# A decoder on one core: softmax attentions whose parts pass through DRAM, and expert results fetched after the last store

## The chip, the cores and the metric

The kernel runs on one core of one Trainium2 chip. Its time is device microseconds from launch to end; smaller is better. PE is the matrix engine (PEld its weight loads), DVE the vector engine, ACT the scalar engine, POOL the GpSimd engine and SP the engine that issues most transfers. Each engine works through its own list of instructions in order and waits on semaphores that the others, or transfers, increment. A transfer (DMA) is issued by SP, ACT or POOL and moved by the core's 16 DMA engines. An indirect transfer, in which POOL fetches rows by a list of indices, is issued by POOL alone.

## The reference

Twelve blocks are applied one after the other to x, four sequences of 256 tokens with 256 features, each as `x = x + block(layernorm(x))`. Five of them are touched by the change: two softmax attentions and three blocks of experts. Cut to that:

```python
x = x + _L0_ffn_ref(_layernorm(x), ...)      # 16 experts, the best 6 per token
x = x + _L1_attn_ref(_layernorm(x), ...)     # 16 heads, causal, positions rotated
x = x + _L2_ffn_ref(_layernorm(x), ...)      # 8 experts, the best 2, and a shared one
x = x + _L3_xattn_ref(_layernorm(x), ctx)    # 32 heads of 8 features, keys from ctx
x = x + _L3_ffn_ref(_layernorm(x), ...)      # 64 experts, the best 4 per token

# softmax attention
scores = einsum('bhqk,bhsk->bhqs', q, k) / sqrt(dk)
out = einsum('bhqs,bhsv->bqhv', softmax(scores), v) @ wo
# experts
top_w, top_i = top_k(softmax(h @ gate_w.T), K)
y = sum over e of combine_weight[:, e] * (silu(h @ w_gate[e].T) * (h @ w_up[e].T)) @ w_down[e].T
```

Everything is float32.

## The kernel before, in words

The residual stream `resid` stays in SBUF as 8 tiles of 128 tokens by 256 features. Each of the twelve stages is a block of its own that begins when every engine has finished the one before. There is no scheduler: the order on each engine is the order of the code.

**Softmax attention** (stages `l1a_` and `l3x_`). Scores have to be near float32 accuracy while PE multiplies bf16. So each side (queries or keys, in two chunks of 128 features: four sides, numbered 0 to 3 in `order`) is split into three bf16 parts, high, middle and low: ACT makes high and middle (lines 1306, 1308), POOL makes low (line 1323), for the last side DVE does. In `l1a_` the order is q0, k0, q1, k1, in `l3x_` it is k0, k1, q0, q1. For one matmul per head, six groups of part rows have to stand below each other in the partitions of one head (`Q_PARTS` and `K_PARTS` say which part each group holds), so the parts are moved by transfers from `parts` (partition = feature and head) to `q_packed` and `k_packed` (partition = group and feature; head and token in the free dimension). Method `load` (line 1325) issues one transfer per group, six per side, each of 16 destination partitions in `l1a_` and 8 in `l3x_`. `sync` (line 1339) does this for all four sides for the first sequence as the parts are made, then again for the second sequence, then for the third and fourth: 72 transfers per attention, all on SP's queue.

Per head, PE makes natural scores (`natural`, lines 1411 and 1417) and DVE takes the negated row maxima (line 1539). After each block of 8 heads POOL splits these maxima in three parts, PE turns them (`negative`), DVE copies them (`neg_rows`, line 1545) and POOL sends them by a transfer of a few KB into three more rows of `q_packed` (line 1383). Only then can PE make the turned scores of that block (`turned`, lines 1433 and 1438), for which it waits on `neg_loaded`; ACT takes exponentials (line 1514), PE mixes the values. `turned` runs 16 heads behind `natural` on the same PE list, so when the maxima's transfer is late the whole pipeline stands. `natural` waits at head 0 and, in `l1a_`, at head 8 for the first sequence, and at the head that begins sequence 1 and 2 for the later transfers.

**Experts** (stages `l0f_`, `l2f_`, `l3f_`). Tokens are listed by expert in blocks of 128 slots: 56, 20 and 64 blocks run here. A loop of four blocks per turn runs on all engines: POOL fetches the rows of x for a block (line 877), PE turns them and multiplies with the weights that SP loads (lines 841, 982, 1001), ACT and DVE do the gating, ACT stores the block's results y into `y_rows` in DRAM (line 1036). Then each token's K results have to be fetched back: K * 8 indirect transfers of POOL (line 901), each 128 rows of 1 KB, added into `resid` by DVE (line 1185) with the token's weight. Before, these are ordered by choice: choice c of all 8 tiles, then choice c + 1. As choice 0 of a token is its expert with the lowest number, and slots are ordered by expert, its results stand in early blocks. The kernel computes for each choice the last block that holds any of its slots (`latest`, line 1124; `latest_rows`, line 960; `last_block`, line 1144), and POOL waits before choice c only for the stores up to that block (lines 893 to 895). The fetches go round a ring of 24 buffers (`BACKS`; 16 of them are the tiles of `h` and `hT`), so from the 25th on each also waits for the accumulation that frees its buffer (line 900).

## Time and profile before

| | us |
|---|---|
| median of 3 runs | 1905.1 (1902.43 to 1910.75) |
| profiled execution, its own time | 1902.78 |
| its span, first to last instruction | 1901.0 |
| PE busy | 1135.7 (60%) |
| DVE busy | 1110.8 (58%) |
| POOL busy | 613.8 (32%) |
| ACT busy | 473.6 (25%) |
| mean granted clock of PE | 0.812 of full speed |

No engine is busy for the whole span; what a change is worth has to be read stage by stage, from what is waited for. The five stages in question lie at 235 to 528 us (`l0f_`), 529 to 664 us (`l1a_`), 1215 to 1386 us (`l2f_`), 1435 to 1645 us (`l3x_`) and 1650 to 1896 us (`l3f_`) of the span. A row of a timeline starts with the start time and the duration in us. What stands in square brackets at its end is how long the engine had been idle before, and what released it.

### The profile page before, as it was taken

The numbers are of one execution on the slowest core, as the hardware profiler recorded it, in microseconds if no ns is written. First come the engines' busy times: TensorE is split into PE (matmuls) and PEld (weight loads), VectorE is DVE, ScalarE is ACT, GpSimd is POOL, SyncE is SP. The second block draws the span as 40 slices with busy tenths as digits, with TensorE's granted clock in tenths as the row PEclk, the third lists the DMA queues.
The fourth block names the chain that finished last, engine by engine and source line by source line (L and its number), as shares of the span: only waits on it lengthen the run. The fifth ranks groups of instructions, "written<-read, shape, count | busy, mean of one in ns | idle before, by whom it ended". The sixth has DMA issues, their size and how long they took to land. (4 is left out here: it accounts for less than half of the span.)

```text
span 1901.0 us, 22737 instructions
## 1 busy us (share of the span) xinstructions
PE 1135.7 (60%) x5644; PEld 714.5 (38%) x5644; DVE 1110.8 (58%) x1872; ACT 473.6 (25%) x881; POOL 613.8 (32%) x646
## 2 busy tenths in 40 slices
PE   5325556995175962552696704798667468648640
PEld 2201134773044720111354503576434124436530
DVE  5759974442554538998876694411457458464324
ACT  2143311221012543320211101332123246413210
POOL 0016613445531104652100082134313212125454
PEclk9669977997587976996798856899878589969985
DMA  6023328994207021421000011245301520188762
GB/s 214 1 92 133 132 67 254 314 314 121 77 21 113 4 71 47 151 89 66 1 0 1 1 14 31 90 122 155 94 14 27 71 38 3 49 266 258 223 182 85
DMA packets 139800, 190.28 MB, mean 100 GB/s; under 512 B 34800, under 2 KB 103554, under 8 KB 139084
## 3 DMA queue, kind: packets, MB, share of 16 engines
q1 hardware_dynamic: 106956, 139.76, 25.8%
q0 software_dynamic: 12608, 31.26, 5.9%
q10 hardware_dynamic: 20160, 18.36, 2.9%
q8 instruction: 35, 0.57, 0.1%
q14 instruction: 41, 0.34, 0.1%
HBM read 140.97 MB, written 35.45 MB: 93 GB/s over the span
## 5 line engine op out<-in xcount | busy, mean ns | idle before, releaser
L462 PE MATMUL psum<-l0s_conv_out,w_ident 128*128 128x512 f32 x128 | 65.0, 632 | 83.4 <-DVE l0s_conv_out L559 83.4
L1539 DVE TENSOR_REDUCE l3x_neg<-psum 128x2 f32<-128x512 f32 x128 | 80.9, 683 | 57.3 <-PE psum L1411 57.3
L462 PE MATMUL psum<-l1s_conv_out,w_ident 128*128 128x512 f32 x128 | 65.6, 638 | 81.2 <-DVE l1s_conv_out L559 81.2
L160 POOL TENSOR_SCALAR rstd<-moments 128x4 f32<-128x4 f32 x24 | 6.5, 269 | 320.9 <-DVE moments L143 320.9
L172 PE MATMUL psum<-w_ident,h 128*128 128x128 f32 x144 | 32.4, 418 | 120.1 <-DVE h L150 120.1
L1514 ACT ACTIVATE l3x_work<-psum 128x512 f32<-128x512 f32 x128 | 72.4, 599 | 83.2 <-PE psum L1433 82.9
L428 POOL TENSOR_TENSOR l1s_xpad<-l1s_du,l1s_bc 128x1024 f32<-128x1024 f32 x32 | 75.3, 2354 | 32.5 <-DVE psum L555 32.3
L428 POOL TENSOR_TENSOR l0s_xpad<-l0s_du,l0s_bc 128x1024 f32<-128x1024 f32 x32 | 75.2, 2352 | 32.6 <-DVE psum L555 32.4
L982 PE MATMUL psum<-l0f_w_in,l0f_xT 128*128 (+1 forms) x224 | 78.6, 474 | 11.4 <-issue 11.3
L982 PE MATMUL psum<-l3f_w_in,l3f_xT 128*128 (+1 forms) x256 | 59.4, 357 | 38.9 <-ACT l3f_xT L1025 18.9
L877 POOL DMA_INDIRECT l3f_x<-l3f_h_rows,l3f_token_now x64 | 61.5, 961 | 62.1 <-PE psum L973 51.3
L184 ACT ACTIVATE hT<-psum 128x512 f32<-128x512 f32 x40 | 21.7, 595 | 228.2 <-PE psum L172 188.2
L555 DVE TENSOR_TENSOR_SCAN psum<-psum,l0s_xpad 128x1024 f32<-128x1024 f32 x32 | 73.2, 2286 | 5.3 <-POOL l0s_xpad L428 5.3
L555 DVE TENSOR_TENSOR_SCAN psum<-psum,l1s_xpad 128x1024 f32<-128x1024 f32 x32 | 73.2, 2286 | 5.2 <-ACT psum L525 5.2
L172 PEld LDWEIGHTS psum<-w_ident,h 128*128 128x128 f32 x144 | 27.8, 217 | 125.7 <-DVE h L150 114.8
L877 POOL DMA_INDIRECT l0f_x<-l0f_h_rows,l0f_token_now x56 | 53.9, 963 | 65.0 <-PE psum L973 50.1
L1155 DVE COPY l0f_gatedT<-psum 88x256 f32<-88x256 f32 x56 | 23.6, 421 | 85.3 <-PE psum L991 54.8
L1155 DVE COPY l3f_gatedT<-psum 96x128 f32<-96x128 f32 x64 | 18.4, 287 | 93.9 <-issue 52.2
L462 PEld LDWEIGHTS psum<-l0s_conv_out,w_ident 128*128 128x128 f32 x128 | 22.2, 193 | 126.2 <-DVE l0s_conv_out L559 110.4
L462 PEld LDWEIGHTS psum<-l1s_conv_out,w_ident 128*128 128x128 f32 x128 | 22.5, 196 | 124.3 <-DVE l1s_conv_out L559 108.2
L982 PEld LDWEIGHTS psum<-l3f_w_in,l3f_xT 128*128 128x128 f32 x256 | 42.2, 198 | 49.5 <-issue 49.4
L1001 PE MATMUL psum<-l0f_w_down,l0f_gatedT 88*128 (+1 forms) x224 | 60.4, 394 | 0.0
(643 smaller groups left out, 3214.1 us busy)
## 6 DMA issues: line engine op xcount, KB each, us to landing
l0f_w_in<-in_l0f_w_in SPq DMA_DIRECT2D x56, 352.0 KB
l0s_bc<-l0s_scratch SPq DMA_DIRECT2D x16, 1024.0 KB, 5.2
l1s_bc<-l1s_scratch SPq DMA_DIRECT2D x16, 1024.0 KB, 5.2
l3f_w_in<-in_l3f_w_in SPq DMA_DIRECT2D x64, 192.0 KB
l0f_w_down<-in_l0f_w_down SPq DMA_DIRECT2D x56, 176.0 KB
l2f_w_in<-in_l2f_w_in SPq DMA_DIRECT2D x24, 352.0 KB
l3f_y_rows<-h SPq DMA_DIRECT2D x16, 512.0 KB, 7.2
l3f_y_rows<-l3f_y ACTq DMA_DIRECT2D x64, 128.0 KB
```

Of the source, the lines that this page charges most:

```text
L160: m.pool_order.link(pool, nc.gpsimd.tensor_scalar(m.rstd[:, 0, tiles], m.moments[:, tiles, 1], EPS, None, ALU.add))
L172: ins = nc.tensor.transpose(m.psum[:, at:at + P], m.h[:, t, k * P:(k + 1) * P], m.ident[:])
L184: nc.scalar.activation(m.hT[:, k, cols], m.pair(k)[:, cols], ACT.Copy).then_inc(m.hT_ready, 1)
L428: nc.gpsimd.tensor_tensor(drive[c], du[:, c, :], bc[s][:, 0, :], ALU.mult).then_inc(drive_ready, 1)
L462: ins = nc.tensor.matmul(m.pair(2 + c)[:, cols], lhsT=m.ident[:], rhs=rhs[:, cols], start=start, stop=stop, skip_group_check=True)
L555: nc.vector.tensor_tensor_scan(state[c], decay[c], drive[c], 0.0, ALU.mult, ALU.add).then_inc(scanned, 1)
L877: nc.gpsimd.indirect_dma_start(x[s][:], None, h_rows, bass.IndirectOffsetOnAxis(ap=token_now[s // 2][:, s % 2:s % 2 + 1], axis=0)).then_in ...
L982: ins = nc.tensor.matmul(in_ps[d % 2], lhsT=xT[d % 2][:, k, :], rhs=w_in[:, bass.ds(place(base + d), 1), k, :].rearrange("p o x -> p (o x) ...
L1001: ins = nc.tensor.matmul(y_ps[d % 2], lhsT=gatedT[d % 2][:, c, :], rhs=w_down[:, bass.ds(place(base + d), 1), c, :].rearrange("p o x -> p ...
L1155: nc.vector.tensor_copy(gatedT[d % 2][:], gT_ps[d % 2]).then_inc(gT_ready, 1)
L1514: nc.scalar.activation(self.prob[i % 8][:, 0:self.keys], self.bank(3 + i % 3)[:, 0:self.keys], ACT.Exp).then_inc(self.exp_done, 1)
L1539: ins = nc.vector.tensor_reduce(self.neg[k % 2][:, :, hl], bank[:, 0:self.keys].rearrange("p (q k) -> p q k", q=self.maxima), AX_X, ALU.ma ...
```

## The change

Two things are changed.

In the attentions each part of a side is stored, as soon as it is made, into a DRAM tensor `scratch` (12 transfers of 128 partitions by 2 KB per attention). Once the three parts of a side are stored, the side is loaded from there into the packed layout by three transfers instead of six per span: groups 0 to 2 (three parts), groups 3 and 4 (two parts), group 5 (one part); `Q_PARTS` and `K_PARTS` are permuted so that the groups of each transfer are contiguous in the scratch. Sides 0 and 1 are loaded for all four sequences at once, side 2 for the first sequence and then for the other three. Side 3, the last to be made, is sent for the first sequence directly from SBUF, one transfer per group as before, and loaded from the scratch for the other three. The score matmuls wait at head 0 for sides 0 and 1, at the head where side 2 and 3 come in (head 0 in `l3x_`, head 8 in `l1a_`) for `first_loaded`, and at the first head of the second sequence for `others_loaded`.

In the experts `latest`, `last_block` and what computes them are gone. POOL waits for the last store of all blocks, and then fetches the results by tile: all K choices of tile 0, then of tile 1. DVE accumulates in the same order, each accumulation after the one before.

```diff
@@ -885,22 +882,16 @@
             with pool.Fori(1, groups) as i:
                 for s in range(GROUP):
                     gather(i, s, False)
-            pool.wait_ge(last_ready, 1)
-            pool.sem_inc(may_gather, 1)
-            for c in range(K):
-
-                if c < K - 1:
-                    last = pool.value_load(last_block[0:1, c:c + 1], min_val=0, max_val=BLOCKS - 1)
-                for s in range(GROUP):
-                    pool.wait_ge(y_stored[s], ((last + GROUP - s) >> 2 if c < K - 1 else groups) * 16 + 16)
-                    pool.sem_inc(may_gather, 1)
-                for t in range(TILES):
-                    q = c * TILES + t
-                    if q >= BACKS:
-                        pool.wait_ge(accumulated, q - BACKS + 1)
-                    nc.gpsimd.indirect_dma_start(
-                        back[q % BACKS], None, y_rows, bass.IndirectOffsetOnAxis(ap=slot_index[:, c, t:t + 1], axis=0)).then_inc(
-                            back_loaded[q % BACKS], 16)
+            for s in range(GROUP):
+                pool.wait_ge(y_stored[s], groups * 16 + 16)
+                pool.sem_inc(may_gather, 1)
+            for q in range(K * TILES):
+                t, c = divmod(q, K)
+                if q >= BACKS:
+                    pool.wait_ge(accumulated, q - BACKS + 1)
+                nc.gpsimd.indirect_dma_start(
+                    back[q % BACKS], None, y_rows, bass.IndirectOffsetOnAxis(ap=slot_index[:, c, t:t + 1], axis=0)).then_inc(
+                        back_loaded[q % BACKS], 16)
-
-            pe.wait_ge(latest_ready, 1)
-            for c in range(K):
-                ins = nc.tensor.matmul(latest_rows[:, c * P:(c + 1) * P], lhsT=latest[:, c:c + 1], rhs=m.ident[:], start=True,
-                                       stop=True)
-            ins.then_inc(latest_turned, 1)
...
             for q in range(K * TILES):
-                c, t = divmod(q, TILES)
+                t, c = divmod(q, K)
                 dve.wait_ge(back_loaded[q % BACKS], q // BACKS * 16 + 16)
                 if c:
-                    dve.wait_ge(accumulated, (c - 1) * TILES + t + 1)
+                    dve.wait_ge(accumulated, q)
                 nc.vector.scalar_tensor_tensor(
                     out=m.resid[:, t, :], in0=back[q % BACKS], scalar=weight[:, c, t:t + 1], in1=m.resid[:, t, :],
                     op0=ALU.mult, op1=ALU.add).then_inc(accumulated, 1)
...
-    Q_PARTS = (0, 0, 1, 0, 2, 1)
-    K_PARTS = (0, 1, 0, 2, 0, 1)
-
-    SPANS = ((0, 1), (1, 2), (2, 4))
+    HIGH, MIDDLE, LOW = range(3)
+
+
+    Q_PARTS = (0, 1, 2, 0, 1, 0)
+    K_PARTS = (2, 1, 0, 1, 0, 0)
+    RUNS = ((0, 3), (3, 5), (5, 6))
+
+    ALL, FIRST, OTHERS = (0, 4), (0, 1), (1, 4)
-    def load(self, eng, span, i, part):
-
+    def place(self, i, part):
+        return part if self.order[i][0] == 0 else 2 - part
+
+    def rows_of(self, i, groups):
 
 
         x, c = self.order[i]
         base, tile = (64 * c, 0) if self.sides == 2 else (0, c * self.hpc)
-        cols = slice(self.SPANS[span][0] * S, self.SPANS[span][1] * S)
-        for r, at in enumerate((self.Q_PARTS, self.K_PARTS)[x]):
+        return self.packed["qk"[x]][base + groups[0] * self.hd:base + groups[1] * self.hd, tile:tile + self.hpc, :]
+
+    def store(self, sp, i, part):
+
+        sp.wait_ge(*((self.high, i + 1), (self.middle, i + 1),
+                     (self.last_split, 1) if i == 2 * KD - 1 else (self.split, i + 1))[part])
+        sp.dma_start(self.scratch[i, self.place(i, part)], self.parts[i][:, part, :]).then_inc(self.stored[i], 16)
+
+    def send(self, sp, part):
+
+        i = 2 * KD - 1
+        sp.wait_ge(*((self.high, i + 1), (self.middle, i + 1), (self.last_split, 1))[part])
+        for r, at in enumerate((self.Q_PARTS, self.K_PARTS)[self.order[i][0]]):
             if at == part:
-                rows = slice(base + r * self.hd, base + (r + 1) * self.hd)
-                loaded = self.loaded[span] if span else self.first_loaded[c]
-                eng.dma_start(self.packed["qk"[x]][rows, tile:tile + self.hpc, cols], self.parts[i][:, part, cols]).then_inc(
-                    loaded, 16)
+                sp.dma_start(self.rows_of(i, (r, r + 1))[:, :, 0:S], self.parts[i][:, part, 0:S]).then_inc(self.first_loaded, 16)
+
+    def load(self, sp, i, span, loaded):
+
+        x, c = self.order[i]
+        sp.wait_ge(self.stored[i], 3 * 16)
+        if x:
+            sp.wait_ge(self.ones_ready, 1)
+        cols = slice(span[0] * S, span[1] * S)
+        for groups in self.RUNS:
+            first = self.place(i, (self.Q_PARTS, self.K_PARTS)[x][groups[0]])
+            src = self.scratch[i, first:first + groups[1] - groups[0]].rearrange("r (f h) t -> (r f) h t", h=self.hpc)
+            sp.dma_start(self.rows_of(i, groups)[:, :, cols], src[:, :, cols]).then_inc(loaded, 16)
 
     def sync(self, sp):
 
-        for span in range(len(self.SPANS)):
-            for i, (x, c) in enumerate(self.order):
-                if span == 0 and x == 1:
-                    sp.wait_ge(self.ones_ready, 1)
-                last = i == 2 * KD - 1
-                made = ((self.high, i + 1), (self.middle, i + 1), (self.last_split, 1) if last else (self.split, i + 1))
-                for part in range(3):
-                    if span == 0:
-                        sp.wait_ge(*made[part])
-                    self.load(sp, span, i, part)
+        for i, part in ((0, self.HIGH), (0, self.MIDDLE), (1, self.HIGH), (0, self.LOW), (1, self.MIDDLE), (2, self.HIGH)):
+            self.store(sp, i, part)
+        self.load(sp, 0, self.ALL, self.early_loaded)
+        self.store(sp, 1, self.LOW)
+        self.store(sp, 2, self.MIDDLE)
+        self.load(sp, 1, self.ALL, self.early_loaded)
+        if self.order[3][0]:
+            sp.wait_ge(self.ones_ready, 1)
+        self.send(sp, self.HIGH)
+        self.store(sp, 3, self.HIGH)
+        self.store(sp, 2, self.LOW)
+        self.send(sp, self.MIDDLE)
+        self.store(sp, 3, self.MIDDLE)
+        self.load(sp, 2, self.FIRST, self.first_loaded)
+        self.send(sp, self.LOW)
+        self.store(sp, 3, self.LOW)
+        self.load(sp, 2, self.OTHERS, self.others_loaded)
+        self.load(sp, 3, self.OTHERS, self.others_loaded)
...
         def natural(i):
-            b, base, tile, h = self.head(i)
-            if b == 0 and h == i:
-                for c in range(KD):
-
-                    if i == (0 if self.sides == 2 else c * self.hpc):
-                        pe.wait_ge(self.first_loaded[c], 16 * 2 * len(self.Q_PARTS))
-            elif i % self.heads == 0:
-                for span, loaded in zip(self.SPANS, self.loaded):
-                    if b == span[0]:
-                        pe.wait_ge(loaded, 16 * KD * 2 * len(self.Q_PARTS))
+            b, base, tile, _ = self.head(i)
+            if i == 0:
+                pe.wait_ge(self.early_loaded, 16 * 2 * len(self.RUNS))
+
+            if i == (0 if self.sides == 2 else self.hpc):
+                pe.wait_ge(self.first_loaded, 16 * (len(self.RUNS) + len(self.Q_PARTS)))
+            if i == self.heads:
+                pe.wait_ge(self.others_loaded, 16 * 2 * len(self.RUNS))
```

SP's list in `l1a_`, where its attention begins. `l1a_parts` on the right of an arrow is SBUF in the rows before (the parts as made). Before:

```order
L1336 DMA l1a_q_packed<-l1a_parts 16x8x256 x6
L1336 DMA l1a_k_packed<-l1a_parts 16x8x256 x6
L1336 DMA l1a_q_packed<-l1a_parts 16x8x256 x6
L1336 DMA l1a_k_packed<-l1a_parts 16x8x256 x6
L1336 DMA l1a_q_packed<-l1a_parts 16x8x256 x6
L1336 DMA l1a_k_packed<-l1a_parts 16x8x256 x6
L1336 DMA l1a_q_packed<-l1a_parts 16x8x256 x6
L1336 DMA l1a_k_packed<-l1a_parts 16x8x256 x6
L1336 DMA l1a_q_packed<-l1a_parts 16x8x512 x6
L1336 DMA l1a_k_packed<-l1a_parts 16x8x512 x6
L1336 DMA l1a_q_packed<-l1a_parts 16x8x512 x6
L1336 DMA l1a_k_packed<-l1a_parts 16x8x512 x6
```

Each row is one side: six transfers of 16 partitions, 8 heads and one sequence, the last four rows with two sequences. In `l3x_`, the second place, SP's list now reads as follows. `l3x_parts<-l3x_parts` is a store (from the parts in SBUF to the scratch in DRAM, which has the same name), line 1345 is a load from the scratch, line 1333 a direct transfer:

```order
L1325 DMA l3x_parts<-l3x_parts 128x1024 x6
L1345 DMA l3x_k_packed<-l3x_parts 24x16384
L1345 DMA l3x_k_packed<-l3x_parts 16x16384
L1345 DMA l3x_k_packed<-l3x_parts 8x16384
L1325 DMA l3x_parts<-l3x_parts 128x1024 x2
L1345 DMA l3x_k_packed<-l3x_parts 24x16384
L1345 DMA l3x_k_packed<-l3x_parts 16x16384
L1345 DMA l3x_k_packed<-l3x_parts 8x16384
L1333 DMA l3x_q_packed<-l3x_parts 8x16x256 x3
L1325 DMA l3x_parts<-l3x_parts 128x1024 x2
L1333 DMA l3x_q_packed<-l3x_parts 8x16x256 x2
L1325 DMA l3x_parts<-l3x_parts 128x1024
```

72 transfers became 33: the keys arrive whole in six large ones, with 24, 16 and 8 destination partitions. Below these rows stand three loads of q0's first sequence and the last direct transfer of q1, which are the last that head 0 waits for, and then one store and six loads of the other three sequences.

POOL's list at the end of the expert loop of `l0f_`, after its last fetch of x. Before:

```order
L893 TENSOR_LOAD l0f_last_block
L893 ISA x2
L895 ISA x4
L901 DMA l0f_back<-l0f_y_rows,l0f_slot_index 128x256 x8
L893 TENSOR_LOAD l0f_last_block
L893 ISA x2
L895 ISA x4
L901 DMA h<-l0f_y_rows,l0f_slot_index 128x256 x8
```

and now:

```order
L886 ISA
L892 DMA l0f_back<-l0f_y_rows,l0f_slot_index 128x256 x8
L892 DMA h<-l0f_y_rows,l0f_slot_index 128x256 x8
L892 DMA hT<-l0f_y_rows,l0f_slot_index 128x256 x8
L892 DMA l0f_back<-l0f_y_rows,l0f_slot_index 128x256 x8
L892 DMA h<-l0f_y_rows,l0f_slot_index 128x256 x8
L892 DMA hT<-l0f_y_rows,l0f_slot_index 128x256 x8
```

The six waits for a choice's own last block became one wait for all stores ahead of all 48 fetches.

## Rows read from the trace of the kernel before

**Rows 1.** Waits in 1435 to 1640 us: engine, line, waited for: us, times, longest

```profile
PE psum L1433 <- DMA l3x_q_packed<-l3x_neg_rows: 31.5, 4, 9.7
```

**Rows 2.** Timeline of DVE in `l3x_`: start us, us, engine, line, instruction

```profile
1472.57 1.22 DVE L1323 TENSOR_TENSOR l3x_parts<-l3x_work,l3x_parts 128x1024 bf16<-128x1024 f32 x1 [1.12 <-ACT l3x_parts L1308]
1479.49 7.27 DVE L1539 TENSOR_REDUCE l3x_neg<-psum 128x2 f32<-128x512 f32 x12 [5.70 <-PE psum L1411]
...
1499.75 0.40 DVE L1545 CAST l3x_neg_rows<-psum 24x256 bf16<-24x256 f32 x1
...
1561.97 0.40 DVE L1545 CAST l3x_neg_rows<-psum 24x256 bf16<-24x256 f32 x1
...
1625.80 0.41 DVE L1545 CAST l3x_neg_rows<-psum 24x256 bf16<-24x256 f32 x1 [1.50 <-PE psum L1465]
```

**Rows 3.** Stretches: us, busy per engine, PE clock, DMA share, GB/s

```profile
1480.00:1490.00 10.00, 9.08 (x32) 2.05 (x32) 10.00 (x19) 0.00 (x0) 2.49 (x8) 0.50 0.64 73
1580.00:1640.00 60.00, 48.93 (x575) 25.72 (x568) 37.73 (x74) 40.26 (x84) 13.59 (x42) 1.00 0.01 3
```

**Rows 4.** Stretch in `l1a_`, same columns

```profile
600.00:610.00 10.00, 4.42 (x59) 3.66 (x57) 2.83 (x6) 2.45 (x7) 0.88 (x5) 0.80 1.16 123
```

**Rows 5.** Timeline of DVE in `l1a_`

```profile
573.97 1.23 DVE L1323 TENSOR_TENSOR l1a_parts<-l1a_work,l1a_parts 128x1024 bf16<-128x1024 f32 x1 [1.12 <-ACT l1a_parts L1308]
...
594.70 0.56 DVE L1539 TENSOR_REDUCE l1a_neg<-psum 128x3 f32<-128x384 f32 x1 [9.16 <-PE psum L1419]
...
598.38 0.40 DVE L1545 CAST l1a_neg_rows<-psum 24x256 bf16<-24x256 f32 x1
...
632.54 0.40 DVE L1545 CAST l1a_neg_rows<-psum 24x256 bf16<-24x256 f32 x1
...
647.75 0.40 DVE L1545 CAST l1a_neg_rows<-psum 24x256 bf16<-24x256 f32 x1
```

**Rows 6.** DMA issues: KB each, median us to landing; stage `l2a_`, through DRAM

```profile
l2a_scratch<-l2a_att SPq DMA_DIRECT2D x8, 128.0 KB, 3.0
```

**Rows 7.** Timeline of POOL in `l3x_`, low part of side 2

```profile
1468.24 2.12 POOL L1323 TENSOR_TENSOR l3x_parts<-l3x_work,l3x_parts 128x1024 bf16<-128x1024 f32 x1 [4.81 <-ACT l3x_parts L1308]
```

**Rows 8.** Line 1336: SP's time to issue, ns min/median/max, first and last start

```profile
L1336 SPq DMA_DIRECT2D l3x_q_packed<-l3x_parts x36: 613/614/3469, 1464.1 to 1529.5; - x36
```

**Rows 9.** Timeline of POOL, end of `l2f_`

```profile
1345.25 0.94 POOL L877 DMA_INDIRECT l2f_x<-l2f_h_rows,l2f_token_now  x1 [1.52 <-PE psum L973]
...
1362.62 1.02 POOL L901 DMA_INDIRECT l2f_back<-l2f_y_rows,l2f_slot_index  x1 [16.23 <-DMA l2f_y_rows<-l2f_y]
```

**Rows 10.** Timeline of POOL, end of `l0f_`

```profile
436.81 0.94 POOL L877 DMA_INDIRECT l0f_x<-l0f_h_rows,l0f_token_now  x1 [1.52 <-PE psum L973]
...
468.15 0.95 POOL L901 DMA_INDIRECT hT<-l0f_y_rows,l0f_slot_index  x1 [0.30 <-issue]
...
490.16 5.63 POOL L901 DMA_INDIRECT l0f_back<-l0f_y_rows,l0f_slot_index  x1 [0.30 <-DVE resid L1185]
...
518.60 0.94 POOL L901 DMA_INDIRECT hT<-l0f_y_rows,l0f_slot_index  x1 [0.30 <-issue]
```

**Rows 11.** Stretches within POOL's early fetches in `l0f_` and `l3f_`, columns as Rows 3

```profile
456.00:462.00 6.00, 0.00 (x0) 0.00 (x0) 0.43 (x1) 0.00 (x0) 4.48 (x6) 0.50 0.39 109
...
1840.00:1844.00 4.00, 0.00 (x0) 0.00 (x0) 0.00 (x0) 0.00 (x0) 3.09 (x4) 0.50 0.50 148
```

**Rows 12.** Timeline of DVE: last copy of y in `l0f_`, next stage's start

```profile
480.27 0.42 DVE L1169 COPY l0f_y<-psum 128x256 f32<-128x256 f32 x1 [1.28 <-PE psum L1001]
...
528.75 1.41 DVE L140 BATCH_NORM_STATS2 stats<-resid 128x6 f32<-128x256 f32 x4 [6.92 <-PEq L2355]
```

**Rows 13.** Timeline of POOL, end of `l3f_`

```profile
1826.08 0.94 POOL L877 DMA_INDIRECT l3f_x<-l3f_h_rows,l3f_token_now  x1 [1.28 <-PE psum L973]
...
1862.17 1.47 POOL L901 DMA_INDIRECT hT<-l3f_y_rows,l3f_slot_index  x1 [13.85 <-DMA l3f_y_rows<-l3f_y]
...
1886.81 0.95 POOL L901 DMA_INDIRECT l3f_back<-l3f_y_rows,l3f_slot_index  x1 [0.30 <-issue]
```

More of the change, by code:

```diff
@@ L708, in experts @@
     table = bank(4)[:, 0:BLOCKS]
-    latest_rows = m.psum[0:1, 5 * 512:5 * 512 + K * P]
     xT_ps = [bank(i)[:, 0:D].rearrange("p (k t) -> p k t", t=P) for i in (0, 1)]
@@ L717, in experts @@
      in_done, silu_done, gate_done, g_turned, gT_ready, down_done, y_ready, filled, may_gather, may_load,
-     accumulated, latest_ready, latest_turned, last_ready) = (
+     accumulated) = (
         sem(s) for s in ("logits", "less_max", "exps", "shared", "goes", "counted", "owner", "owners_filled",
@@ L721, in experts @@
                          "xT", "in_done", "silu", "gate", "g_turned", "gT", "down_done", "y", "filled",
-                         "may_gather", "may_load", "accumulated", "latest", "latest_turned", "last"))
+                         "may_gather", "may_load", "accumulated"))
     in_loaded, down_loaded, y_stored = (
@@ L1265, in __init__ @@
         self.last_split = sem("last_split")
-        self.first_loaded = [sem(f"first_loaded{c}") for c in range(KD)]
-        self.loaded = [None] + [sem(f"loaded{i}") for i in range(1, len(self.SPANS))]
+        self.scratch = m.nc.dram_tensor(tag + "parts", (2 * KD, 3, P, T), BF16).ap()
+        self.stored = [sem(f"stored{i}") for i in range(2 * KD)]
+        self.early_loaded, self.first_loaded, self.others_loaded = sem("early"), sem("first"), sem("others")
         self.neg_loaded = m.neg_sems[tag]
```

6 lines of the change are left out of this document (removed).

## The prediction, made before the changed kernel ran

> **What bounds the kernel now.** The page comes first: no engine is busy for more than 60% of the span, so the change is worth what the waits in its five stages are worth. I read the waits of each stage, then the timelines of the engines that wait, then the table of stretches for clock and DMA.
>
> In `l3x_` PE waits 31.5 us, in four pieces of up to 9.7 us, for one kind of transfer, the few KB of negated maxima [rows 1]. The timeline shows what this costs: from the second copy of maxima rows (1499.75) to the seventh (1561.97) 5 blocks take 62.2 us, from there to the last (1625.80) 9 blocks take 63.8 us, 7.09 us each [rows 2]. So 62.2 - 5 * 7.09 = 26.8 us are lost. It is the packing that is in the way: while it runs, the core moves 73 GB/s at a DMA share of 0.64, and 3 GB/s once it is over [rows 3]. SP issues its transfers at 0.61 us each, one took 3.5 us, the queue being full [rows 8]. The small transfers of POOL go through the same 16 engines.
>
> `l1a_` shows the same: 123 GB/s at a full share [rows 4]; from 598.38 to 632.54 3 blocks take 34.2 us where later ones take 7.6 each (15.2 for two), so 11.4 us are lost, and before that DVE stands 9.16 us until 594.70, because head 16 needs sequence 1 [rows 5].
>
> In the expert stages I looked at POOL's end. In `l2f_`, where the fetches come after the last store, 17.4 us pass from the last fetch of x to the first fetch of results [rows 9]. In `l0f_` POOL fetches early, 24 results back to back until 468.15 [rows 10]. In that time everything else stops: in 456 to 462 PE and ACT are busy 0 us, DVE 0.43, at a DMA share of only 0.39; in `l3f_`, 1840 to 1844, PE, DVE and ACT are at 0 while POOL fetches at the same pace [rows 11]. The last copy of y in `l0f_` is therefore made at 480.27, 43.5 us after the last fetch of x [rows 10, 12]. A fetch and the 0.30 us behind it are 1.25 us [rows 10]. The early fetches seem to hide 24 * 1.25 = 30 us of work and to delay the loop by some 27 us (43.5 against about 16).
>
> **The attentions.** Removed are 144 transfers, added 66. Bytes: a side is six groups of 256 KB, 1.5 MB; packing moves 6.3 MB per attention as before, the stores add 3.1 MB.
>
> *When can `l3x_` start?* The low part of side 2 is made at 1470.4 [rows 7], the last low part at 1472.57 + 1.22 = 1473.8, and DVE's first reduction starts at 1479.49 [rows 2]. After the change the last direct transfer stands on SP behind the loads of side 2, which wait for its third store. That store is issued behind three direct transfers at about 1472.1 and takes 3.0 us to land [rows 6]: 1475.1, with the issues in between 1475.5. Three loads and the direct transfer at 0.6 each [rows 8] give 1477.9; with the same 3.0 us 1480.9, and the first reduction 0.7 us later, 1481.6: cost 2 us. The keys, 1.5 MB each, are issued near 1463 and 1469 and have 11 us or more; if they come late, another 6.
>
> *What does the pipeline lose afterwards?* The loads of the last three sequences, 2.4 MB, are issued around 1479 to 1483. How fast they go no row shows. Lower bound is today's rate with 8 destination partitions, 73 GB/s [rows 3]: 32 us, and then the waits for the maxima last to about 1512 and half of the 26.8 us remains. The other bound is that they land as fast as SP issues them, six at 0.6 us and 3.0 us: 7 us. I take something near twice today's rate, as the three loads of a side write 24, 16 and 8 partitions and can run side by side: 123 GB/s with 16 partitions [rows 4] points there, so 16 us, done at 1497, when the first block's maxima are due anyway. Then all 26.8 us go. What comes next is PE's clock: it is at 0.50 in 1480 to 1490 [rows 3], and at full clock PE is busy 82% of the time, 5.8 us per block. A block at half clock takes up to 11.6 us instead of 7.1. I charge 3.5 us for one such block less what the trace of before also pays. `l3x_`: -26.8 + 2 + 3.5 = -21 us, bounds -27 and 0.
>
> The port rule stands by itself: the Trainium skill (SBUF — State Buffer, section Door 1: The DMA port swizzle) says that what a transfer gets depends on how many of 16 ports its partitions reach, four neighbouring partitions sharing one. By it 8 partitions reach 2 ports and 16 reach 4, and the trace agrees in the ratio, 73 against 123 GB/s [rows 3, 4]; at 27 GB/s per port, its figure, 24 partitions would get 163, and the sum for `l3x_` would be the one above.
>
> *`l1a_`.* The start is set by ACT's copies of the values and stays. The last low part is made at 573.97 + 1.23 = 575.2 [rows 5], and SP's list is the one of `l3x_`, where 4.1 us passed from there to the end of the last direct issue: 579.3. The side's store lands at 582.7, the loads are issued until about 584.5, and 2.4 MB end at 599 by the rate of [rows 4] or at 589 by twice that. With 48 and 32 partitions in the large loads I take 590.5, 4 us before 594.70. Then the 11.4 us go too, less 3 us for a low clock: -12 us, bounds -18 and 0.
>
> **The experts.** Removed ahead of the loop: one small reduction and a wait on DVE, 12, 4 and 8 small matmuls on PE. All but a part in `l2f_` lie beside the first fetch of x; I count -1 us for the three stages (bounds -3 and 0).
>
> At the end of `l0f_` POOL now waits for all stores. If the engines stop *because* POOL fetches back to back, the loop ends as in `l2f_`: first fetch at 436.81 + 17.4 = 454.2, the 48th 47 * 1.25 = 58.8 us later, at 513.0, against 518.60 [rows 10]: -6 us. In `l3f_` the same gives 1826.08 + 17.4 = 1843.5; that loop is bound by its loads, so 2 us more, and 31 * 1.25 = 38.8 us: 1884.3 against 1886.81 [rows 13]: -3 us. In `l2f_` nothing moves but the order. Accumulations (0.48 us) follow the fetches (1.25 us) in either order. Experts: -10 us.
>
> One fetch of `l0f_` took 5.63 us while DVE worked off a backlog of accumulations without a pause [rows 10]. The Trainium skill (SBUF — State Buffer, section SBUF: two separate sides) says that POOL cannot write descriptors while DVE holds the port they share. By it the 5.63 us fetch goes with the backlog. That is in the 1.25 us per fetch above; if it stayed in both stages, the sum would be 9.4 us higher.
>
> **Sum.** Against the profiled execution's own 1902.8 us (span 1901.0 and 1.8 around it; the median of the runs is 1905.1, 0.1% higher): 1902.8 - 21 - 12 - 10 = 1860 us.
>
> **Rivals.**
> - *The engines stop for another reason, say the code at the loop's exit, and the late fetches are bare* (slower). For it: the stop reaches the last turn and the exit. Against it: `l2f_` leaves the same loop without a stop [rows 9], and both stops lie inside POOL's run of fetches [rows 10, 11, 13]. Price: `l0f_` 480.27 + 1.7 + 58.8 = 540.8 instead of 518.6, +22; `l3f_` 1862.17 + 38.8 = 1901.0 instead of 1886.8, +14. With the attentions' -33 and -1 before the loops: 1905 us, no change. If the longer runs each hold one more fetch of 5.6 us, +9, and the attentions give the middle of their bounds, -23, it is 1924 us. It decides for slower once the attentions give less than about 32 us.
> - *DRAM's detour does not clear the queues.* The small transfers wait behind large loads as behind the many small ones, and the start is late: attentions -10 instead of -33. For it: 3.1 MB more are moved, and each store must land first [rows 6]. Against it: half the transfers and twice the partitions. 1902.8 - 10 - 10 = 1883 us.
> - *More than I count goes:* the clock stays up as PE no longer stands, and `l0f_` enters the next stage sooner than the 10.2 us after its last fetch [rows 10, 12]: -60, 1843 us.
>
> **Chances.** The forecast 0.50 with a range of its own of 1850 to 1873; more gain 0.14; detour in vain 0.16; bare fetches as no change 0.10, as slower 0.10. A measurement of this kernel tells 0.5%, 9.5 us, from no change: against the median, below 1895.6 is faster and above 1914.6 slower. Faster 0.81, same 0.09, slower 0.10. The range 1834 to 1902 takes in the detour and the upper gain and leaves out the bare fetches.
>
> **What would show it.** Right: in `l3x_` no wait of PE for the maxima above 3 us after the second block, and blocks at 7.1 us from about 1500 on; the last copy of maxima rows some 19 us sooner after the first reduction; in `l1a_` head 16 before 591; in `l0f_` 16 to 18 us from the last fetch of x to the first of results, PE never at 0 between them, then 48 fetches at 1.25 us. Wrong: PE and ACT still idle for 14 us at the loop's exit with no fetch running; a DMA rate below 80 GB/s during the loads of `l3x_`; the first scores of `l3x_` more than 5 us later after the last low part than now; fetches slower than 1.25 us when 48 stand in a row.

## The result, and the profile after

The changed kernel takes 1917.4 us, the kernel before 1904.1 (medians of 10 runs each): a ratio of 1.0071, 95% interval 1.0056 to 1.0086. That is slower by 13 us; the forecast was 1860 us. The profiled execution, which all rows and stage lengths are read from, has a span of 1917.8 us against 1901.0.

The stages, each from POOL's first instruction of line 160 to the next stage's, in us. Three of the experiments stand beside the two kernels; the middle stages, which nothing touches, vary by 3 us from trace to trace, `l0f_` by as much.

| trace | `l0f_` | `l1a_` | middle | `l2f_` | `l3a_` | `l3x_` | `l3f_` | span |
|---|---|---|---|---|---|---|---|---|
| before | 266.8 | 162.1 | 522.8 | 172.8 | 45.8 | 217.3 | 249.6 | 1901.0 |
| after | 261.9 | 170.3 | 519.6 | 176.7 | 45.4 | 234.3 | 245.8 | 1917.8 |
| experts_only | 261.7 | 159.4 | 519.8 | 174.6 | 44.7 | 220.9 | 246.0 | 1889.9 |
| attention_only | 264.9 | 167.1 | 522.6 | 172.9 | 45.6 | 230.8 | 249.2 | 1915.4 |
| direct_first | 262.0 | 157.1 | 522.2 | 174.5 | 47.0 | 201.9 | 244.5 | 1872.7 |

The loss is `l3x_`, +17.0, and `l1a_`, +8.2. PE's waits in 1470 to 1648 us of the changed kernel answer [rows 1] (line waited at, releaser: us in total, times, longest):

```profile
PE psum L1425 <- DMA l3x_q_packed<-l3x_parts: 46.8, 1, 46.8
PE psum L1447 <- DMA l3x_q_packed<-l3x_neg_rows: 11.2, 1, 11.2
```

The 31.5 us at the maxima are down to one wait of 11.2, as hoped. But PE now stands 46.8 us ahead of its first scores. DVE's timeline of the same stage answers [rows 2]: the last low part, then the first reduction 40.09 us later, where it was 5.70. So the start costs 34.4 us more. From that reduction to the end of the stage it takes 154.3 us and not 171.9: 17.5 us come back.

```profile
1476.44 1.22 DVE L1309 TENSOR_TENSOR l3x_parts<-l3x_work,l3x_parts 128x1024 bf16<-128x1024 f32 x1 [1.12 <-ACT l3x_parts L1294]
1517.76 7.26 DVE L1553 TENSOR_REDUCE l3x_neg<-psum 128x2 f32<-128x512 f32 x12 [40.09 <-PE psum L1425]
```

What PE waits for stands in SP's timeline (start us, us that the group spans, engine, line, transfer, count):

```profile
1466.51 1.09 SPq L1345 DMA_DIRECT2D l3x_k_packed<-l3x_parts  x3
1467.64 4.77 SPq L1325 DMA_DIRECT2D l3x_parts<-l3x_parts  x2
1486.94 1.06 SPq L1345 DMA_DIRECT2D l3x_k_packed<-l3x_parts  x3
...
1498.01 0.91 SPq L1325 DMA_DIRECT2D l3x_parts<-l3x_parts  x1
1510.90 2.19 SPq L1345 DMA_DIRECT2D l3x_q_packed<-l3x_parts  x3
1513.13 0.63 SPq L1333 DMA_DIRECT2D l3x_q_packed<-l3x_parts  x1
```

Between 1472.4 and 1486.9 SP issues nothing, and again from 1498.9 to 1510.9. Each time it stands at a load, for a store to land. SP's waits in 1440 to 1540 say so, and the last line of the stores' own view (line 1325) says how late one was:

```profile
SPq L1345 <- DMA l3x_parts<-l3x_parts: 27.6, 3, 14.5
```
```profile
DMA to landing us min/median/max: 2.0/2.9/20.2
```

A store of 256 KB lands in 2.0 us, and in up to 20.2 where a whole-side load of 1.5 MB was issued just ahead of it: the one issued at 1490.70, the last of side 2, lands at 1510.88. Behind a late store stand the side's load, the direct transfers of the last side, and its stores.

In `l1a_` it is the same, smaller. DVE's first reduction comes 15.7 us after the last low part, 568.34 + 1.22, not 1.6; then head 16 has to wait too, until 609.51 where it was 594.70 [rows 5]:

```profile
585.29 4.29 DVE L1553 TENSOR_REDUCE l1a_neg<-psum 128x3 f32<-128x384 f32 x8 [15.73 <-PE psum L1433]
...
609.51 0.56 DVE L1553 TENSOR_REDUCE l1a_neg<-psum 128x3 f32<-128x384 f32 x1 [12.54 <-PE psum L1433]
```

Behind head 16 the stage is 11.3 us shorter than before.

The experts went nearly as told. POOL's timeline at the end of `l0f_`, answering [rows 10]:

```profile
436.02 0.95 POOL L874 DMA_INDIRECT l0f_x<-l0f_h_rows,l0f_token_now  x1 [1.52 <-PE psum L958]
...
455.15 0.97 POOL L892 DMA_INDIRECT l0f_back<-l0f_y_rows,l0f_slot_index  x1 [17.98 <-DMA l0f_y_rows<-l0f_y]
```

The stretch from 444 to 450, at the loop's end, of the changed kernel and then of the kernel before (columns as in [rows 3]):

```profile
444.00:450.00 6.00, 6.00 (x29) 4.19 (x28) 2.98 (x9) 1.26 (x4) 0.00 (x0) 1.00 0.16 55
444.00:450.00 6.00, 3.17 (x15) 1.96 (x13) 0.00 (x0) 0.70 (x2) 4.48 (x6) 1.00 0.45 128
```

PE is busy throughout, where in the kernel before it slows beside POOL's fetches, and then stands still in 456 to 462 [rows 11]. The last copy of y is made at 452.04, not 480.27. That the stop goes when the fetches come late is shown. By what the early fetches stop the other engines is not: for PE's longest piece of it, 11.3 us, the profile names no releaser.

### The profile page after: what moved, and what is told of

Its sections match the earlier page's. It is cut to its first block and busy times, and to the rows that moved or that the text cites. A ratio compares the mean times of both kernels' runs of the same rounds, so it can differ in the third digit from the quotient of the medians.

```text
span 1917.8 us, 22502 instructions
## 1 busy us (share of the span) xinstructions
PE 1110.8 (58%) x5620; PEld 704.3 (37%) x5620; DVE 1113.1 (58%) x1866; ACT 473.7 (25%) x881; POOL 603.5 (31%) x646
## 5 line engine op out<-in xcount | busy, mean ns | idle before, releaser
L1425 PE MATMUL psum<-l3x_k_packed,l3x_q_packed 48*128 48x256 bf16 x256 | 43.7, 304 | 51.1 <-DMA l3x_q_packed<-l3x_parts 46.8
L1553 DVE TENSOR_REDUCE l1a_neg<-psum 128x3 f32<-128x384 f32 x64 | 34.8, 558 | 42.5 <-PE psum L1433 42.1
```

Source lines behind the costliest of these rows:

```text
L1425: ins = nc.tensor.matmul(out[:, qt * S:(qt + 1) * S], lhsT=q[:, qt * P:(qt + 1) * P], rhs=k, start=True, stop=True)
L1553: ins = nc.vector.tensor_reduce(self.neg[k % 2][:, :, hl], bank[:, 0:self.keys].rearrange("p (q k) -> p q k", q=self.maxima), AX_X, ALU.ma ...
```

## The experiments

All ratios and intervals are against the kernel before, run beside each of the others on the same chip; the runs come from several chips, so that ratios compare better than medians.

**Which part loses.** `experts_only`: the attention class of before, the expert stages of after. `attention_only`: the other way round.

> The attentions are those of the kernel before, the three expert stages those of the changed kernel. If the loss sits in the attentions alone, this is faster than before by what the stages' lengths show in the two traces, l0f -4.9, l2f +3.9, l3f -3.9 us: 1904.1 - 4.9 = 1899 us. Rival: the expert stages gain nothing by themselves (l3f is shorter only since it starts later or at another clock): 1904, and l0f and l3f no shorter than 266.8 and 249.7 us.

Measured 1897.2 us, ratio 0.9976 (0.9946 to 1.0006); `l0f_` -5.1, `l2f_` +1.8, `l3f_` -3.6 in the trace. The interval takes in no change; `l0f_` and `l3f_` have the lengths of after.

> The attentions are those of the changed kernel, the expert stages those of the kernel before. If the two parts add up: 1904.1 + 25 = about 1922 to 1929 us (l1a +8.2, l3x +16.9), slower by 1.0 to 1.3%. Rival: the parts do not add up (clock, or the l2f that is 3.9 us longer): under 1918 or over 1932.

Measured 1925.9 us, ratio 1.0131 (1.0051 to 1.0212). The parts add up within the intervals, and the attentions alone lose.

**What stands ahead of what.** `first_ahead` loads the first sequences of all sides before the others of any:

```
-        self.load(sp, 0, self.ALL, self.early_loaded)
+        self.load(sp, 0, self.FIRST, self.early_loaded)
...
-        self.load(sp, 1, self.ALL, self.early_loaded)
+        self.load(sp, 1, self.FIRST, self.early_loaded)
...
-        self.load(sp, 2, self.OTHERS, self.others_loaded)
-        self.load(sp, 3, self.OTHERS, self.others_loaded)
+        for i in range(2 * KD):
+            self.load(sp, i, self.OTHERS, self.others_loaded)
```

> The changed kernel, but sides 0 and 1 load only their first sequence where they loaded all four, and the other three sequences of all four sides are loaded at the end. Volume theory: the 1.5 MB loads of sides 0 and 1 stand in the DMA engines ahead of the stores and of the first sequences, at about 100 GB/s in l3x. Then the first reduction of l3x, 40.1 us after the last low part, comes 7 to 10 us after it, near 1485; the other sequences are 4.7 MB at 98 GB/s, 48 us, done near 1533, and l3x gets about 20 us shorter, l1a 0 to 3: 1890 to 1905 us. Round-trip theory (a store to DRAM and a load from it take long whatever stands before them): the first reduction stays within 5 us of where it is, 1914 to 1920 us.

Measured 1897.4 us, ratio 0.9981 (0.9950 to 1.0012), 20 us below the changed kernel. The first reduction of `l3x_` comes 9.95 us after the last low part, and no store of that stage takes longer than 3.6 us to land. But PE's waits for the maxima in `l3x_` are 21.0 us, where the changed kernel had 11.2: there the other sequences of the keys had been loaded while PE stood, here they are still to come. In `l1a_` PE now stands 27.5 us at head 16, for all of the others. `in_pieces` leaves the order and only cuts the two loads of ALL into FIRST and OTHERS at their place:

> The changed kernel, but the loads of sides 0 and 1, which carry all four sequences in packets of over 8 KB, are cut into first sequence and others at the same place in SP's order; the bytes and their order stay. Volume theory: nothing changes, first reduction of l3x 38 to 42 us after the last low part, 1913 to 1921 us. Packet theory: it is the long packets, which hold a DMA engine for microseconds each, that make a store of 256 KB wait 15 to 20 us; in pieces the stores of l3x land in under 8 us and the start comes 15 us or more sooner: 1895 to 1905 us.

Measured 1916.8 us, ratio 1.0111 (1.0070 to 1.0152); first reduction 37.1 us after the last low part, latest store 15.3 us. The long packets cost 3 us of the 34 at most; the rest is what stands ahead. `three_spans` adds to `first_ahead` that sequence 1 of all sides goes ahead of 2 and 3:

> As the kernel with the first sequences ahead, but the other three sequences are loaded in two steps, sequence 1 of all sides and then 2 and 3, and head 16 of l1a (head 32 of l3x) waits for sequence 1 alone. In l1a that kernel stood 27.5 us at head 16 for all 4.7 MB. Order theory (what matters is which bytes go first): the wait falls to under 10 us, l1a gets 15 to 20 us shorter, l3x stays within 4: 1877 to 1885 us, about 1% faster than the kernel before. Rival, the transfers only trade places (what is gained at head 16 is lost at the maxima, whose small transfers then queue): 1892 to 1900 us.

Measured 1881.6 us, ratio 0.9895 (0.9853 to 0.9937). `l1a_` went from 172.2 to 162.8, as PE's wait at head 16 fell from 27.5 us to 5.5. `l3x_` fell too, by 6.3. `direct_first` sends the first sequence from SBUF as the kernel before did, with the stores behind:

```
+        for i in range(2 * KD):
+            for part in range(3):
+                self.send(sp, i, part, self.early_loaded if i < 2 else self.first_loaded)
+                if i < 2 * KD - 1:
+                    self.store(sp, i, part)
...
+        for i in range(2 * KD):
+            self.load(sp, i, self.SECOND, self.second_loaded)
+        for i in range(2 * KD):
+            self.load(sp, i, self.REST, self.rest_loaded)
```

> As the kernel with three steps, but the first sequence of every side goes from SBUF to SBUF directly, as in the kernel before (24 transfers), and only sequences 1 to 3 take the detour through DRAM, from stores issued behind the direct transfers of the part. If the detour's price for the first sequence is the landing of the third store (2 to 3.6 us) and its issue: first reduction of l3x 5 to 7 us after the last low part instead of about 10, both attentions 3 us shorter than with three steps: 1872 to 1880 us. Rival (a direct transfer of one group, 8 partitions, is so much slower in the engines than a load of 24 that it eats this): equal to three steps or up to 6 us slower.

Measured 1875.4 us, ratio 0.9860 (0.9817 to 0.9903). Its first reduction:

```profile
1471.68 3.68 DVE L1551 TENSOR_REDUCE l3x_neg<-psum 128x2 f32<-128x512 f32 x6 [5.91 <-PE psum L1423]
```

`direct_again` is the same kernel once more, on another chip:

> The kernel with the first sequence sent directly a second time, beside the one with six groups: 1873 to 1878 us if its 1.4% over the kernel before stand, above 1885 if they were chance.

Measured 1872.9 us, ratio 0.9870 (0.9821 to 0.9920).

**Why a store behind a load is late.** `own_queue` issues the two ALL loads from ACT, behind its copies of sides 2 and 3, and leaves the stores on SP:

> The changed kernel, with the whole-side loads of sides 0 and 1 issued by ACT between its copies, so that they stand in another DMA queue than SP's stores. Queue theory (a store waits because it stands behind the load in its own queue): the stores of l3x land in under 5 us instead of up to 20, SP no longer waits 27.6 us for them, and the first reduction comes 12 us or more sooner: 1895 to 1906 us. Engine theory (each DMA engine works off the load's packets whatever queue they are in): the longest store still takes over 12 us, the time stays within 1911 to 1922 us.

Measured 1919.3 us, ratio 1.0092 (1.0052 to 1.0132). The stores of `l3x_` in its trace:

```profile
DMA to landing us min/median/max: 2.0/2.0/33.2
```

The queue theory falls: in a queue without the loads a store still took up to 33.2 us. The Trainium skill says as much (DMA: Bandwidth & Descriptors, section Issuing engines are not separate DMA queues): whichever engine starts them, transfers end up on the same DMA engines. The 33.2 is no price of a second queue: ahead of that store stand both loads, 3 MB, which ACT issues from 1473.7 and 1478.1 on, where in the changed kernel SP's wait keeps the second load back.

`wide_keys` lets the same loads of `l3x_` write 128 partitions of a spare tile. It leaves the packed keys out and computes its scores with keys of one, so only its times count:

> The changed kernel, with one thing altered in l3x: the loads of both key sides move the same bytes from the same place in DRAM, but write all 128 partitions of a spare tile instead of 24, 16 and 8 partitions of the packed keys (the scores are then computed with keys of one; l1a is as in the changed kernel). Destination theory (the loads are slow because of the few partitions that they write): 1.5 MB go at the rate of the stores, 250 GB/s instead of about 100, the stores behind them land in under 6 us, and the first reduction comes 8 to 12 us after the last low part instead of 40: 1885 to 1895 us. Volume theory (what is read back from DRAM is slow wherever it goes): the start stays 30 us or more behind the last low part, 1908 to 1919 us.

Measured 1890.5 us, ratio 0.9947 (0.9919 to 0.9974). First reduction after 14.04 us. The stretch in which the second load runs (columns as in [rows 3]), and the loads' landings from the view of DMA issues (KB each, us):

```profile
1474.00:1478.00 4.00, 0.00 (x0) 0.00 (x0) 0.80 (x1) 2.65 (x3) 0.00 (x0) 0.50 1.02 376
```
```profile
l3x_wide<-l3x_parts SPq DMA_DIRECT2D x2, 768.0 KB, 4.5
...
l3x_wide<-l3x_parts SPq DMA_DIRECT2D x2, 256.0 KB, 6.3
```

From the first issue to the last landing, the 1.5 MB of a side now take 7.1 to 7.4 us. In the changed kernel a store issued right behind such a side landed 19.3 us later. The 376 GB/s hold some other transfers too. The wide loads also go in packets of 2 KB and not of 32 KB, but that is not it: `in_pieces`, with short packets, left the start late. The later loads of the changed kernel, alone in 1520 to 1530 and 1530 to 1540, go at 104 and 78 GB/s:

```profile
1520.00:1530.00 10.00, 7.58 (x28) 1.66 (x26) 8.93 (x16) 0.00 (x0) 2.95 (x10) 0.50 0.96 104
1530.00:1540.00 10.00, 1.05 (x10) 0.53 (x10) 0.00 (x0) 0.41 (x1) 0.00 (x0) 0.50 0.67 78
```

But the wide loads may also be shared by more DMA engines. `wide_seven` writes 119 partitions and leaves out the same:

> As the kernel with the wide key loads, but they write 119 partitions instead of 128 (93% of the bytes; the scores are again computed with keys of one). The Trainium skill (DMA: Bandwidth & Descriptors, section Why a DMA increments its semaphore by 16 and not by 1) says that a transfer is spread over the largest number of DMA engines, at most 16, that divides its outermost size: 119 would give 7, and the 24, 16 and 8 partitions of the real loads 12, 16 and 8. This run tells the destination from the spreading, which the wide kernel changed together. If the partitions decide: the loads stay far faster than the real ones, 150 GB/s or more, first reduction under 22 us after the last low part, 1888 to 1900 us. If the spreading decides: the DMA share stays near 0.45 while they run and the loads are slower than the real ones, under 100 GB/s; first reduction 40 us or more after the last low part, 1911 to 1925 us.

Measured 1902.8 us, ratio 1.0012 (0.9985 to 1.0039); first reduction after 23.85 us, between the two bounds on record. A stretch while a wide load runs:

```profile
1484.00:1488.00 4.00, 0.00 (x0) 0.00 (x0) 0.00 (x0) 0.00 (x0) 0.00 (x0) 0.50 0.47 161
```

161 GB/s at a share of 0.47, against 78 to 104 at 0.67 to 0.96: per unit of engine time the wide destination takes in about three times as much. Of the 26 us that `wide_keys` took off the start, 16 are left with the wide loads on fewer engines. So the few partitions are the main cause. The share agrees with the rule of the Trainium skill (DMA: Bandwidth & Descriptors, section Why a DMA increments its semaphore by 16 and not by 1) for 119: 7 of 16 engines is 0.44. And the engines cost something as well: behind the 1.43 MB of such a side SP waited 7.9 us at the next load (1474.23 to 1482.12), where `wide_keys` waited 2.2 and the changed kernel 14.5. `six_groups` is `direct_first` with the engines evened out and the same 48 destination partitions per side: all six groups are stored, sequences 1 to 3 alone, and a load is one transfer.

> As the kernel with the first sequence sent directly (1875), but all six groups of a side are stored (sequences 1 to 3 alone, 4.7 MB per attention instead of 3.1), so that each load is one transfer into 48 partitions (96 in l1a) instead of three of 24, 16 and 8. If the loads of l3x are held back by uneven spreading over the DMA engines: the busiest engine gets 3 of 48 rows instead of 4, the loads go a quarter faster, and the waits for the maxima in l3x fall from 18.0 us to about 12: 1866 to 1872 us. If the few partitions are the bound: waits of 16 us or more, and the 1.6 MB more per attention cost 0 to 6 us: 1875 to 1882 us.

Measured 1868.0 us, ratio 0.9827 (0.9780 to 0.9873): the lowest median of the study, by the ratios 2.4% below the changed kernel. Its 5 us below `direct_again` are four runs against four, 1862 to 1872 against 1871 to 1880, and so hardly clear of the noise. PE's waits for the maxima in `l3x_` are 14.4 us, between the two theories' 12 and 16, and the rate there is 170 and 158 GB/s in two stretches of 10 us, where `direct_again` has 138 and 115. But `l3x_` itself is no shorter, 204.6 us against 203.3: two of the blocks after the waits take 10.4 and 8.7 us instead of 8.4 and 7.1, with PE busy 9.38 us of 1500 to 1510 at a granted clock of 0.50. What is gained is in `l1a_`, 153.3 us against 156.6.

**What the waits for the maxima are worth.** `paced` is `direct_first`, but SP waits for the landing of one block's maxima before each portion of the later loads (`sp.wait_ge(self.neg_loaded[k % 2], ...)` ahead of one or two sides).

> As the kernel with the first sequence sent directly (1875), but the later sequences are issued in portions, each only once the negated maxima of one block have landed: l3x sequence 1 behind blocks 0 and 1, sequences 2 and 3 one side behind each of blocks 2 to 5; l1a sequences 2 and 3 behind blocks 0 and 1. Queue theory (the few KB of maxima wait since they stand in the engines behind megabytes of loads): the waits for the maxima, 18.0 us in l3x and 7.4 in l1a, fall to under 5 and 3, and 12 to 18 us go: 1857 to 1864 us. Rival (the loads then come late for heads 32 and 64 of l3x, or TensorE's low clock at the start holds the blocks at 10 us anyway): 1870 to 1880 us.

Measured 1876.7 us, ratio 0.9855 (0.9813 to 0.9897): no gain over `direct_first`. The waits did fall, from 18.0 to 7.3 us in `l3x_`, but the stage took 205.3 us against 201.9. Its stretches:

```profile
1490.00:1500.00 10.00, 7.30 (x70) 3.37 (x70) 5.79 (x11) 5.60 (x13) 2.38 (x9) 0.83 0.52 85
...
1520.00:1530.00 10.00, 8.79 (x70) 3.99 (x66) 5.92 (x12) 4.79 (x10) 1.94 (x6) 0.66 0.61 82
```

From 1490 to 1540 PE's granted clock is 0.66 to 0.83, a mix of its levels of 1.2 and 2.4 GHz, and 0.59 in 1540 to 1550, while PE is busy 7 to 9 us of each 10; four blocks take 10.5 to 11.1 us instead of 7.1. The clock falls six times between 1485 and 1545, and ahead of each fall PE had stopped for 1.0 to 2.4 us, four times for the maxima and twice for a later load. In `direct_first`, which stands twice for long and then no more, the granted clock is 0.50 until 1510 and 0.99 and 1.00 from there on. `paced_direct` has the same portions without stores or DRAM:

> The same portions at the same places, but no store and nothing through DRAM: every group is a direct transfer from SBUF, as in the kernel before. If the detour matters beyond the order (a load of 24 or 48 partitions against a transfer of 8 or 16): 4.7 MB at 73 GB/s are 64 us in l3x, heads 64 come late, 10 us or more above the paced kernel, 1868 to 1885 us. If order and portions are all there is: within 4 us of it.

Measured 1906.5 us, ratio 1.0004 (0.9981 to 1.0028), 30 us above `paced`: the detour does pay, once it is out of the way of the first sequence. How much of that its larger transfers give is not shown, since `paced_direct` lacks the stores too, and these speed things up by themselves, as the next runs show.

`late_by_slot` puts the late fetches of `direct_first` back into the order of before:

> As the kernel with the first sequence sent directly (1875.4), but the late fetches of the experts' results go in the order of the kernel before, slot after slot, and not tile after tile. Only the order differs; a fetch is 1.25 us and an accumulation 0.48 in both: within 3 us of 1875. Rival (by tile each accumulation waits for the one before on the same tile): up to 5 us faster.

Measured 1878.9 us, ratio 0.9875 (0.9834 to 0.9916). The order of the fetches is worth nothing that can be told.

**The stores by themselves.** `stores_added`, and `stores_again` a second time, is the kernel before plus a store behind each part's transfers; nobody reads what is stored. `tiny_stores` is the same with 16 rows each, `stores_behind` with all twelve behind the first sequences.

> The kernel before with the twelve stores of the parts to DRAM added behind the direct transfers of each part, and nobody reads them. If stores are cheap (2 to 3 us each, 250 GB/s): the issues cost SP 12 * 0.35 us, some of it ahead of the last direct transfers, 1 to 4 us per attention, 1904 to 1911 us. Rival (their 3.1 MB per attention hold the engines as the loads do): 10 us per attention, 1920 us or more.

Measured 1893.1 us, ratio 0.9964 (0.9932 to 0.9996): work was added and the kernel got faster, by an interval that barely leaves out no change.

> The kernel before with the twelve full stores added between the direct transfers, a second time, to see whether its 1893 us (0.9964 of before) stand. If they do: 1889 to 1897 us, and l3x again moves over 85 GB/s behind the first sequences. If they were chance: 1899 to 1907 us and 64 to 75 GB/s.

Measured 1895.2 us, ratio 0.9968 (0.9935 to 1.0000); `l3x_` 201.1 us, as in the first (200.7), against 217.3 in the kernel before. `l1a_` got some 3 and 5 us longer.

> The kernel before with twelve stores added at the places where the full stores stood, but of 16 rows of 2 KB each instead of 128. The full stores made the kernel 0.4% faster, and in l3x the direct transfers that follow them ran at 88 to 119 GB/s instead of 64 to 68. Spacing theory (twelve more issues shift which DMA engines work on which partitions at a time, or how far SP runs ahead): the same gain, 1890 to 1898 us, and over 85 GB/s in the 40 us behind the last first-sequence transfer of l3x. Rival (it takes the 256 KB of each store, or the gain was chance): as before, 1899 to 1907 us, and 64 to 75 GB/s.

Measured 1905.1 us, ratio 1.0018 (0.9987 to 1.0049), `l3x_` 214.8.

> The kernel before with the same twelve full stores, but all behind the last transfer of the first sequences and ahead of sequence 1. Spacing within the first sequences plays no part then. If the stores as such help: 1890 to 1898 us. If only stores between the first transfers do: 1900 to 1912 us, as 3.1 MB at 250 to 400 GB/s (8 to 12 us) now stand ahead of sequence 1, for which l1a waits.

Measured 1901.4 us, ratio 0.9996 (0.9961 to 1.0031), but `l3x_` is 204.0. Two stretches of equal place in `l3x_`, of the kernel before and then of `stores_again`, with the very same transfers:

```profile
1509.00:1519.00 10.00, 4.53 (x40) 1.86 (x40) 2.70 (x5) 3.25 (x8) 1.11 (x2) 0.58 0.57 68
```
```profile
1507.00:1517.00 10.00, 5.13 (x56) 2.33 (x48) 4.28 (x8) 2.72 (x7) 1.94 (x6) 0.84 0.56 98
```

The DMA share is the same, the rate is 98 instead of 68 GB/s. At the same distance from the first reduction `stores_added` has 102 GB/s, `stores_behind` 83 and `tiny_stores` 70. So it takes the bytes of the full stores, not their number; put behind, they help as well, though less. Why is open.

## Why the prediction was wrong

- *"The last direct transfer stands on SP behind the loads of side 2, which wait for its third store ... takes 3.0 us to land": the step that failed.* The dependence was seen and its price taken from a store on an empty DMA queue [rows 6]. With 1.5 MB of loads ahead, two stores held SP 14.5 and 12 us. `l3x_` started 34 us later behind its last low part instead of 2 (40.1 against 5.7), `l1a_` 14 instead of 0. So `l3x_` came out at +17.0 us instead of -21 and `l1a_` at +8.2 instead of -12. `first_ahead` changed only the order of the loads, and 20 us came back. The forecast's own sign of being wrong, first scores more than 5 us later, is the one that came.
- *"The keys are issued near 1463 and 1469 and have 11 us or more; if they come late, another 6."* They were issued at 1466.5 and 1486.9. The allowance was for the keys' own landing; what else shared the DMA engines with them was left out.
- *The rate of the loads, 123 GB/s or more in `l3x_`, 123 to 246 in `l1a_`.* `l3x_` showed 104 and 78 where the loads are alone. By the port rule of the Trainium skill that the forecast cited (SBUF — State Buffer, section Door 1: The DMA port swizzle), 24 partitions would have got 163; the traces don't show that, though `wide_keys` bears its direction out. The 73 against 123 GB/s that the forecast took as agreement are a ratio of 1.7, and the rule's is 2. The 73 GB/s of [rows 3] was no fixed price of 8 partitions either: with the same transfers `stores_added` had 102 where the kernel before had 68.
- *"Then all 26.8 us go", blocks 2 to 6: too large, and what came of it in part by luck.* In the changed kernel the same five blocks take 41.4 us instead of 62.2, and the one before them 3.2 us more: 17.5 us, not 26.8, and less than the 34.4 that the start cost. And it was had cheaply: the keys' 3 MB went while PE stood, and 2.4 MB were left for later. With the start in time 4.7 MB are left, the waits for the maxima are 18.0 us in `direct_first` and 21.0 in `first_ahead`, and `l3x_` gains 15.5 us in `direct_first`.
- *The 3.5 us for PE's clock.* A single block at half clock was charged. `paced` shows the larger price: stops of 1.0 to 2.4 us that recur go with a clock that is low or falls again and again for 70 us, and what the shorter waits saved is gone.
- *`l1a_`, head 16 before 591.* It came at 609.5. What lies behind head 16 did give the 11.3 us (11.4 were forecast); the stage lost by its start. With the start in time `three_spans` and `direct_first` gained 0 and 5 us there, not 12.
- *Experts, -10 us: mechanism right, size off.* `l0f_` -4.9 against -6, `l3f_` -3.8 against -3. Missed was `l2f_`, +3.9 in this trace and +1.7 to +2.7 in the others with late fetches. The forecast read it as a stage whose fetches came after the last store already [rows 9], but the first of them did not wait for it: there the first fetch now waits for the last store, 3.1 us behind the last copy of y (1363.85, 1366.99), where it came 1.3 us behind (1361.35, 1362.62). The 17.4 us from the last fetch of x to the first of results, taken from that stage, were therefore short: `l0f_` needed 19.1 (436.02, 455.15). The rival of bare fetches is refuted. The 5.63 us fetches are gone.
- *The rival "DRAM's detour does not clear the queues"* named a part of the cause, but its price was a smaller gain and not a loss; it did not ask what a *store* costs behind a load, only what the small transfers of maxima cost. Of the -33 forecast for the attentions the right order gives about two thirds: the two stages are 20.4 us shorter in the trace of `direct_first` and 21.5 in that of `six_groups`.

## What to carry to other kernels

Where SP waits for a transfer to land, price it behind everything that is in the DMA engines by then, on any queue, and not by its landing on an empty one; a transfer into few partitions holds the engines much longer than its bytes suggest. Move what the next consumer needs first ahead of all else, and send the rest behind; the same 6.3 MB per attention gave 1917 or 1875 us by order and by the way of the first sequence alone. And count a removed stall only after asking what PE's clock does with the stops that remain.

## What the hardware showed that I had not expected

- A store of 256 KB lands in 2.0 us alone, in up to 20.2 behind a 1.5 MB load into 24, 16 and 8 partitions, and in up to 33.2 behind two such loads in another queue.
- 1.5 MB land in 7.1 to 7.4 us in 128 partitions, in a stretch of 376 GB/s in all; into the few partitions they went at 78 to 104 GB/s.
- A granted clock that had risen fell again after PE stopped for 1.0 to 2.4 us, six times in a row (`paced`).
- Twelve added stores of 256 KB per attention raise the rate of unchanged direct transfers behind them from 68 GB/s to between 83 and 102 at the same DMA share, in `stores_added`, `stores_again` and `stores_behind`; twelve of 32 KB do not (70). What does this stays open.
